# Cross-attention over 12544 keys: the weighted sum with the values stationary in four column groups

## What was changed

- The values are kept in fp32, 16 columns and a one, and are the stationary operand: 17 columns in one of four groups of 32 columns of the array. Successive heads take successive groups.
- The fp32 weights of a head, 128 keys by 128 queries, stream past them. There is one fp32 matmul for a head and a quarter, in place of two bf16 and fp16 ones.
- `weights_lo`, the splits that fill it, and the three-part split of the values are gone.
- VectorE copies projected keys and values out of PSUM, which ScalarE did.
- Each quarter of scores is followed by a half projection and by the weighted sum of the quarter before. Values are projected in the first two quarters of a chunk and keys in the last two.
- The key stacking transfers wait for the copied keys only.
- The sum now stands with the heads' values on the partitions, so it is copied out of PSUM, turned by four transposes and then divided.

```diff
-VP = 3
-VC = VP * HD + 1
-VS = VC + 1
+VC = HD + 1
+CG = 32
...
-        weights_lo = [ssb(f"weights_lo{i}", [P, HH * T], FP16) for i in range(4)]
...
-        v_st = [ssb(f"v_st{i}", [P, KEYT, H, VS], BF16) for i in range(RING)]
-        v_rest = ssb("v_rest", [P, KEYT * D])
+        v_st = [ssb(f"v_st{i}", [P, KEYT, H, VC]) for i in range(RING)]
...
-            if c.has(k - 2 * GC):
-
-
-                sp.wait_ge(s("weights"), Q4 * c.n(k - 2 * GC + 1))
-            else:
-                sp.wait_ge(s("k_hi"), c.n(k + 1))
+            sp.wait_ge(s("k_hi"), c.n(k + 1))
...
-        def pool_values(pool, s, c, k):
-
-            b = c.ring(k)
-            rest = v_rest[:, :].rearrange("p (t h d) -> p t h d", t=KEYT, h=H)
-            pool.wait_ge(s("v_rest"), c.n(k + 1))
-            nc.gpsimd.tensor_tensor(v_st[b][:, :, :, HD:2 * HD], rest,
-                                    zero[:, :].unsqueeze(2).unsqueeze(3).to_broadcast([P, KEYT, H, HD]),
-                                    ALU.add).then_inc(s("v_mid"), 1)
-            pool.wait_ge(s("v_mid"), c.n(k + 1))
-            nc.gpsimd.tensor_tensor(v_st[b][:, :, :, 2 * HD:3 * HD], rest, v_st[b][:, :, :, HD:2 * HD],
-                                    ALU.subtract).then_inc(s("v_ready"), 1)
...
-                    pe.wait_ge(s("v_rest"), c.n(k))
+                    pe.wait_ge(s("v_ready"), c.n(k))
...
             t, half = i // 2, i % 2
             b = c.ring(0)
-            pe.wait_ge(s("weights_lo"), Q4 * c.n(0) + (i + 1))
+            pe.wait_ge(s("weights"), Q4 * c.n(0) + (i + 1))
             if i == 0:
                 pe.wait_ge(s("v_ready"), c.n(1))
-            hi = hi_view(weights_f[i][:, :])
             for h in range(HH):
-                for w in (hi, weights_lo[i][:, :]):
-                    mm = nc.tensor.matmul(o_ps[half][:, h * VS:h * VS + VC], w[:, h * T:(h + 1) * T],
-                                          v_st[b][:, t, half * HH + h, 0:VC], start=False, stop=False,
-                                          skip_group_check=True)
+                row, col = divmod(half * HH + h, Q4)[::-1]
+                mm = nc.tensor.matmul(o_ps[0][CG * row:CG * row + VC, col * T:(col + 1) * T],
+                                      v_st[b][:, t, half * HH + h, :], weights_f[i][:, h * T:(h + 1) * T],
+                                      start=False, stop=False, skip_group_check=True)
             mm.then_inc(s("weighted"), 1)
...
                     pe_scores(pe, s, c, i)
-                    if i < 2 and c.has(AHEAD):
-                        pe_keys(pe, s, c, AHEAD, i)
-                    if i >= 2 and c.has(2):
-                        pe_values(pe, s, c, 2, i - 2)
-
-                    if i == 1 and c.has(-1):
-                        for j in (2, 3):
-                            pe_weighted(pe, s, Chunk(c.u - 1, c.it), j)
-                    if i == 3:
-                        for j in (0, 1):
-                            pe_weighted(pe, s, c, j)
+                    if i < 2 and c.has(2):
+                        pe_values(pe, s, c, 2, i)
+
+                    if i >= 2 and c.has(AHEAD):
+                        pe_keys(pe, s, c, AHEAD, i - 2)
+
+                    if i == 0 and c.has(-1):
+                        pe_weighted(pe, s, Chunk(c.u - 1, c.it), 3)
+                    if i > 0:
+                        pe_weighted(pe, s, c, i - 1)
             chunks(pe, body)
-            for i in (2, 3):
-                pe_weighted(pe, s, Chunk(NCH - 1), i)
+            pe_weighted(pe, s, Chunk(NCH - 1), 3)
...
-                    if i == 1 and c.has(AHEAD):
-                        act_keys(act, s, c, AHEAD)
-                    if i == 3 and c.has(2):
-                        act_values(act, s, c, 2)
...
         def dve_keys(dve, s, c, k):
             b = c.group(k)
+            dve.wait_ge(s("keys"), c.n(k + 1))
+            if c.refills(k):
+                dve.wait_ge(s(f"stack{b}"), 16 * NDMA * (c.fills(k) - 1))
+            nc.vector.tensor_copy(k_hi[b][:, :, c.cols(k)], k_ps3).then_inc(s("k_hi"), 1)
             dve.wait_ge(s("k_hi"), c.n(k + 1))
             nc.vector.tensor_tensor(k_lo[b][:, :, c.cols(k)], k_ps3, k_hi[b][:, :, c.cols(k)].bitcast(F32),
                                     ALU.subtract).then_inc(s("k_lo"), 1)
 
         def dve_values(dve, s, c, k):
             b = c.ring(k)
-            dve.wait_ge(s("v_hi"), c.n(k + 1))
-            if c.has(k - 1):
-                dve.wait_ge(s("v_ready"), c.n(k))
-            nc.vector.tensor_tensor(v_rest[:, :].rearrange("p (t h d) -> p t h d", t=KEYT, h=H),
-                                    v_ps3.rearrange("p t (h d) -> p t h d", h=H), v_st[b][:, :, :, 0:HD],
-                                    ALU.subtract).then_inc(s("v_rest"), 1)
-
-        def dve_weights(dve, s, c, i):
-
-            dve.wait_ge(s("weights"), Q4 * c.n(0) + (i + 1))
-            nc.vector.tensor_tensor(weights_lo[i][:, :], weights_f[i][:, :], hi_view(weights_f[i][:, :]),
-                                    ALU.subtract).then_inc(s("weights_lo"), 1)
+            dve.wait_ge(s("values"), c.n(k + 1))
+            if c.has(k - RING):
+                dve.wait_ge(s("weighted"), Q4 * c.n(k - RING + 1))
+            nc.vector.tensor_copy(v_st[b][:, :, :, 0:HD], v_ps3.rearrange("p t (h d) -> p t h d", h=H))\
+              .then_inc(s("v_ready"), 1)
...
-                    dve_weights(dve, s, c, i)
-                    if i == 1 and c.has(AHEAD):
+                    if i == 1 and c.has(2):
+                        dve_values(dve, s, c, 2)
+                    if i == 3 and c.has(AHEAD):
                         dve_keys(dve, s, c, AHEAD)
-                    if i == 3 and c.has(2):
-                        dve_values(dve, s, c, 2)
             chunks(dve, body)
...
+        def dve_attend(dve, s):
+
+            dve.wait_ge(s("weighted"), Q4 * NCH)
+            nc.vector.tensor_copy(o_sb[:, :], o_ps[0][:, :]).then_inc(s("o_sb"), 1)
+
+        o_turned = s_ps[0][:, 0:512].rearrange("p (h c) -> p h c", c=CG)
+
+        def dve_normalise(dve, s):
+
+            dve.wait_ge(s("o_turned"), 1)
+            nc.vector.reciprocal(rden[:, :], o_turned[:, :, HD]).then_inc(s("rden"), 1)
+            dve.wait_ge(s("rden"), 1)
+            nc.vector.tensor_tensor(xa[:, :, :], o_turned[:, :, 0:HD],
+                                    rden[:, :].unsqueeze(2).to_broadcast([P, H, HD]), ALU.mult)\
+              .then_inc(s("attended"), 1)
+
+        def pe_attend(pe, s):
+
+            pe.wait_ge(s("o_sb"), 1)
+            for n in range(Q4):
+                mm = nc.tensor.transpose(s_ps[0][:, n * T:(n + 1) * T], o_sb[:, n * T:(n + 1) * T], ident)
+            mm.then_inc(s("o_turned"), 1)
...
-            den = [o_ps[half][:, 0:HH * VS].rearrange("p (h c) -> p h c", c=VS)[:, :, VC - 1] for half in range(2)]
-            dve.wait_ge(fast("weighted"), Q4 * NCH)
-            for half in range(2):
-                nc.vector.tensor_scalar(den_ok[:, half * HH:half * HH + HH], den[half], FIN, None, ALU.is_lt)\
-                  .then_inc(epi("den_ok"), 1)
-            dve.wait_ge(epi("den_ok"), 2)
+            dve_attend(dve, fast)
+            dve.wait_ge(fast("o_sb"), 1)
+            nc.vector.tensor_scalar(den_ok[:, :], o_sb[:, :], FIN, None, ALU.is_lt).then_inc(epi("den_ok"), 1)
+            dve.wait_ge(epi("den_ok"), 1)
             nc.vector.tensor_reduce(n_ok[:, :], den_ok[:, :], AX_X, ALU.add).then_inc(epi("n_ok"), 1)
+            dve_normalise(dve, fast)
             dve.wait_ge(epi("all_ok"), 1)
...
-            for half in range(2):
-                parts = o_ps[half][:, 0:HH * VS].rearrange("p (h c) -> p h c", c=VS)[:, :, 0:VP * HD]
-                nc.vector.tensor_reduce(xa[:, half * HH:half * HH + HH, :],
-                                        parts.rearrange("p h (t d) -> p h d t", t=VP), AX_X, ALU.add)\
-                  .then_inc(epi("num"), 1)
-                nc.vector.reciprocal(rden[:, half * HH:half * HH + HH], den[half]).then_inc(epi("num"), 1)
-            dve.wait_ge(epi("num"), 4)
-            nc.vector.tensor_tensor(xa[:, :, :], xa[:, :, :], rden[:, :].unsqueeze(2).to_broadcast([P, H, HD]),
-                                    ALU.mult).then_inc(epi("attended"), 1)
...
```

More of the change, by code:

```diff
@@ L67 @@
 MAXK = 64
-CONST = {"ident": P, "pair": 2, "eye": H, "causal": P, "head": H // KT, "slot": E * EW}
+CONST = {"ident": P, "pair": 2, "eye": H, "causal": P, "head": H // KT, "slot": E * EW, "den_row": 1}
 EARLY = P + 2 + H
@@ L86, in constants @@
         "slot": np.broadcast_to(np.arange(E * EW), (P, E * EW)),
+        "den_row": (r[:, None] % CG == HD),
     }
@@ L129, in perceiver_kernel @@
         rstd = sb("rstd", [P, 1])
-        ones = sb("ones", [P, 1])
         minus_half = sb("minus_half", [P, 1])
-        zero = sb("zero", [P, 1])
-        den_ok = sb("den_ok", [P, H])
+        o_sb = sb("o_sb", [P, 512])
+        den_ok = sb("den_ok", [P, 512])
+        rden = sb("rden", [P, H])
+        xa = sb("xa", [P, H, HD])
```

(44 more changed lines are left out.)

## What the kernel has to compute

```python
def proj(x, W):
    y = jnp.einsum('bse,fe->bsf', x, W)
    return y.reshape(x.shape[0], x.shape[1], NUM_HEADS, HEAD_DIM)
q = proj(xq, Wq)      # xq: 1 x 128 x 256, layer-normed
k = proj(xk, Wk)      # xk = xv = context, 1 x 12544 x 256
v = proj(xv, Wv)
dot = scaling * jnp.einsum('bmhf,bnhf->bhmn', q, k)
attn = jax.nn.softmax(dot, axis=-1)
out = jnp.einsum('bhmn,bnhf->bmhf', attn, v)
return jnp.einsum('bmhf,ehf->bme', out, Wo_hf) + bo
...
x = x + _L0_xattn_ref(_layernorm(x), ctx_1024, ctx_1024, ...)
x = x + _L0_attn_ref(_layernorm(x), ...)
x = x + _L0_ffn_ref(_layernorm(x), ...)
```

## Baseline

| what | value |
|---|---|
| time, median of 3 runs | 482.09 us (482.06 to 482.53) |
| span of the profiled execution | 479.5 us |
| TensorE (PE) busy | 406.4 us, 85% |
| VectorE (DVE) busy | 427.3 us, 89% |
| ScalarE (ACT) busy | 279.9 us, 58% |
| GpSimd (POOL) busy | 290.9 us, 61% |
| last weighted sum | 427.3 us into the span |

### Profiler output for the unedited kernel

The page is one execution under the profiler, slowest core; times in us unless marked ns, Lnnn a source line. Parts: engine busy times, 40 slices in busy tenths (PEclk is TensorE's granted clock), DMA queues, the critical chain, the costliest instruction groups (busy, mean ns, idle before and its releaser), DMA issues.

```text
span 479.5 us, 13640 instructions
## 1 busy us (share of the span) xinstructions
PE 406.4 (85%) x5465; PEld 368.0 (77%) x5467; DVE 427.3 (89%) x371; ACT 279.9 (58%) x359; POOL 290.9 (61%) x170
## 2 busy tenths in 40 slices
PE   7497989888998898899888988998898889747797
PEld 4497979888888797789777987897888878634344
DVE  4947999999999999999999999999999999973622
ACT  3326767766767576568575766675676767530010
POOL 5538567686768676867677676768676866600000
PEclk9858989999989999899999899998998999987999
DMA  5165876449638756577487476674973555009800
GB/s 192 44 155 131 236 170 147 116 102 253 154 83 207 175 135 180 122 168 211 87 234 153 103 203 153 140 206 92 220 189 79 127 133 129 8 5 357 344 2 12
DMA packets 25378, 71.42 MB, mean 149 GB/s; under 512 B 6144, under 2 KB 7040, under 8 KB 23296
## 3 DMA queue, kind: packets, MB, share of 16 engines
q1 hardware_dynamic: 18576, 58.63, 47.7%
q10 hardware_dynamic: 6768, 12.32, 9.4%
HBM read 33.05 MB, written 0.13 MB: 69 GB/s over the span
## 4 chain that ended last, share of the span: by engine, by line
DVE 33%; issue 25%; POOL 21%; PE 13%; ACT 5%; ACTq 2%; DVEq 1%; DMA 1%; POOLq 0%; SPq 0%
DVE weights_lo L715 22%; POOL ctx_lo L397 10%; POOL v_st L405 9%; ACT weights_f L657 5%; DVE v_rest L708 3%; PE k_ps L462 3%; POOL v_st L409 2%; DVE k_lo L700 2%; DVE kst L642 2%; ACTq L334 2%; PE s_ps L1153 2%; PE s_ps L497 1%; PE k_ps L1172 1%; PE s_ps L1106 1%; PE o_ps L511 1%
## 5 line engine op out<-in xcount | busy, mean ns | idle before, releaser
L715 DVE TENSOR_TENSOR weights_lo<-weights_f 128x1024 f16<-128x1024 f32 x196 | 333.3, 1736 | 6.7 <-ACT weights_f L657 4.3
L657 ACT ACTIVATE weights_f<-s_ps 128x1024 f32<-128x1024 f32 x196 | 200.1, 1025 | 124.5 <-POOL ctx_lo L397 67.5
L405 POOL TENSOR_TENSOR v_st<-v_rest,zero 128x512 bf16<-128x512 f32 x49 | 78.5, 1602 | 115.3 <-DVE v_rest L708 115.3
L497 PE MATMUL s_ps<-q_st,kst 128*128 128x256 f32 x784 | 135.6, 297 | 0.2
L497 PEld LDWEIGHTS s_ps<-q_st,kst 128*128 128x128 f32 x784 | 109.1, 195 | 0.9 <-issue 0.4
L397 POOL TENSOR_TENSOR ctx_lo<-ctx_f,ctx_hi 128x512 fp32r<-128x512 f32 x49 | 104.0, 2122 | 9.3 <-ACT ctx_hi L600 9.2
L511 PE MATMUL o_ps<-v_st,weights_f 128*128 128x49 bf16 x1568 | 100.5, 186 | 8.2 <-DVE weights_lo L715 6.8
L409 POOL TENSOR_TENSOR v_st<-v_rest,v_st 128x512 bf16<-128x512 f32 x49 | 97.3, 1987 | 3.8
L511 PEld LDWEIGHTS o_ps<-v_st,weights_f 128*128 128x128 bf16 x1568 | 86.8, 98 | 16.5 <-DVE weights_lo L715 10.8
L511 PE MATMUL o_ps<-v_st,weights_lo 128*128 128x49 bf16 x1568 | 98.4, 184 | 0.0
L462 PE MATMUL k_ps<-ctx_hi,wk_hi 128*128 128x256 f32 x196 | 47.3, 326 | 48.8 <-POOL ctx_lo L397 41.6
(11 more groups left out here) (133 smaller groups left out, 331.8 us busy)
## 6 DMA issues: line engine op xcount, KB each, us to landing
kst<-k_hi SPq DMA_DIRECT2D x192, 128.0 KB, 3.9
m_sb<-in_m SPq DMA_DIRECT2D x16, 1024.0 KB, 5.6
kst<-k_lo SPq DMA_DIRECT2D x96, 128.0 KB, 3.7
ctx_f<-in_ctx_t ACTq DMA_DIRECT2D x47, 256.0 KB, 3.4
wq_sb<-in_wq SPq DMA_DIRECT2D x1, 768.0 KB, 5.7
w_sb<-in_w SPq DMA_DIRECT2D x1, 768.0 KB, 5.3
ctx_f<-in_ctx_t SPq DMA_DIRECT2D x2, 256.0 KB, 4.3
m_sb<-in_wk SPq DMA_DIRECT2D x1, 256.0 KB, 3.0
```

The source lines that it names most:

```text
L405: nc.gpsimd.tensor_tensor(v_st[b][:, :, :, HD:2 * HD], rest, zero[:, :].unsqueeze(2).unsqueeze(3).to_broadcast([P, KEYT, H, HD]), ALU.add) ...
L497: mm = nc.tensor.matmul(s_ps[half][:, j * 2 * T:(j + 1) * 2 * T], kst[b][:, p, key0:key0 + P], q_st[:, p, :, :].rearrange("p a q -> p (a q ...
L657: nc.scalar.activation(weights_f[i][:, :], s_ps[i % 2][:, :], ACT.Exp).then_inc(s("weights"), 1)
L715: nc.vector.tensor_tensor(weights_lo[i][:, :], weights_f[i][:, :], hi_view(weights_f[i][:, :]), ALU.subtract).then_inc(s("weights_lo"), 1)
```

## Forecast, written ahead of the run

TensorE was to replace VectorE as the bound, at 7.0 instead of 8.1 us a chunk: 54 us off over 49 chunks, start-up about 1 us longer, 482 - 54 + 1, about 429 us, between 408 and 460 us.

## Measured

New time over old: 0.9675, so faster.

The kernel after takes 466.33 us (median of 4 runs, 464.34 to 468.31) against 482.07 us before (481.49 to 482.53). The ratio is 0.9675, 95% interval 0.9644 to 0.9706. That is faster, by 15.7 us where 53 us were forecast, and outside the range of 408 to 460 us.

The account below looks back on a forecast made before the run.

Parts of the forecast that it names:

- The bound: Full chunks: VectorE's six operations set 8.1 us a chunk; without the splits TensorE sets 7.0 us, 54 us off over 49 chunks.
- The price of the columns: Weighted sum on TensorE: four 128-column halves together take 0.12 to 0.14 us, sixteen such sets 1.9 to 2.2 us a chunk.
- the fear: Weighted sum: 64 short halves paid singly at 60 ns cost 3.8 us, chunk 8.6 us, kernel about 507 us; slower: chance 0.09.
- bubbles and the clock: TensorE's full chunks: an estimated allowance that raises the chunk from 6.8 us to 7.0 us.
- The end: End of the kernel: stays as long as before, so it adds nothing to the forecast.
- the prediction's 7.0 us: TensorE's chunk: 4.7 us scores and projections, 1.9 to 2.2 us weighted sum, making 6.8 us, then bubbles and clock.

## Review

### Why the prediction was right about the direction and wrong about the size

**The bound, and that it goes.** The prediction said that VectorE's splits of the weights set 8.1 us a chunk and that TensorE would take over. Right. VectorE's busy time fell from 238 to 64 us in 240 us of full chunks, TensorE's rose from 212 to 240 us. With the old matmuls and only half of each split kept, the kernel took 407.5 us, at 6.60 us a chunk: VectorE was what held it. The turned sum did not get a chunk that short, 6.86 us with one burst and 7.77 us with four: the gain comes from relieving VectorE, and four bursts a chunk in column groups took most of it back on TensorE.

**The price of the columns.** An fp32 matmul shows in the trace as two halves, and a burst is a run of the weighted sum's matmuls with nothing else between. The prediction put sixteen fp32 halves of 128 columns in four column groups at 0.48 to 0.56 us a quarter, from the expert layers' rows, and feared that short pieces are paid one by one at 60 ns. Bursts of 16, 32 and 64 halves took 0.56, 1.00 and 1.87 us, so a half costs 27 ns and sixteen cost 0.435 us, less than the estimate. Four column groups do run side by side, with their weight loads hidden, and the fear did not come true.

**The step that failed: the sum had no term for going in and out of the column groups.** It took scores, projections and weighted sum as if they followed each other without loss, plus 0.2 us a chunk for bubbles and the clock. The main cause of the small gain is that each burst of the weighted sum costs 0.325 us beyond its columns: 0.20 us ahead of it, counted from the weight loads, in which no matmul starts, and 0.125 us behind it. Four bursts a chunk make 1.3 us, 64 us over 49 chunks. TensorE's chunk is then 4 x (0.46 + 0.72 + 0.435) = 6.46 us of work and 1.3 us of switches, 7.76 us; measured were 7.77 us. The same matmuls in two bursts a chunk took 433.9 us, in one burst 428.0 us, against 466.3 us in four. That two bursts land within 5 us of the 429 us predicted is luck in part: the two switches left in a chunk (0.65 us) nearly cancel against 0.5 us that the prediction had too much for columns, bubbles and clock. The end, which the prediction left as long, grew a little: from the last piece of the sum to the end of the profiled execution it was 52.2 us before and is 54.1 us after.

**What the cost hangs on.** With the same four bursts in fp32 but on the full array, the gap ahead was gone and 0.02 us were left behind it (416.1 us; that kernel computes something other than the weighted sum). With bf16 in the column groups both gaps stayed, although the pieces were shorter (412.9 us, lower bits left out). So it is neither fp32 nor the shortness of the bursts, but the change between the full array and its column groups. Whether narrow stationary operands would cost the same outside the groups no run shows. The Trainium skill, "TensorEngine Tiling (Array Packing)", Key Properties, states that changing the tiling mode, not just the tile, drains TensorE. The runs here agree in the time: inside a burst, successive groups start 0.007 us apart, and only the change from and to the full array costs, 0.325 us a round trip. That it is a drain, the traces do not say.

**What the trace before held.** The rows that the prediction used come from the expert layers, which use four column groups in bursts of dozens of long matmuls; they gave the rate inside a burst and nothing of its edges. But the same stage shows the edges too. Between two of its bursts stand eight fp32 halves of 128 columns on the full array:

```profile
469.07 0.86 PEld L1165 LDWEIGHTS s_ps<-c_sb,hid 128*128 128x128 f32 x8 [0.41 <-issue]
...
470.10 1.93 PE L1172 MATMUL k_ps<-m_sb,hid_t 128*32 128x256 f32 x32
```

The burst ahead starts at 467.24 and has eight sets of four, 0.216 us each, so its columns end at 468.96. Until the next burst, at 470.10, are 1.14 us, and the eight halves, which start 0.109 us apart, need 0.87 us of it. The profile shows no wait for another engine there, so the round trip costs 0.27 us. By the diff there are four a chunk: 1.1 us in each chunk, or 53 us, that the sum could have had from the trace before and put at nothing.

**A false trail.** After the change the trace names ScalarE's exponential as what scores waited for, 36 us in all. By the code scores wait for the exponential two quarters back; the one named ends just ahead of them because both follow the same rhythm. In the last chunks, where no projections stand between, the next scores start while the exponential is still running, and doing the sum in two bursts takes 32 us off with no exponential less. So it is not the exponential that holds the scores in the full chunks.

**Clock.** The prediction allowed for the granted clock of 0.96 before. With TensorE never idle it is 1.00. So the prediction's 7.0 us had 0.5 us too much for work and clock, and lacked 1.3 us of switches: the difference of the two is the 0.8 us that it missed in each chunk.

### What to carry to other kernels

Column groups give four narrow matmuls for the time of one, but entering and leaving them costs about a third of a microsecond on this kernel. A profile that has such bursts anywhere shows the price at their edges. Count the changes in the order of the program and multiply: here the same work in two bursts instead of four was worth 32 us, more than twice what the whole change gained. Interleaving small pieces to hide waits is only worth it where a wait would else be seen; with an engine busy for all of its time there is none to hide, and larger bursts win until something else runs short (a transfer, and the work left for the end, with one burst a chunk).

### What the runs showed of the hardware that was not expected

- Full array to four column groups and back: 0.20 us ahead (counted from the weight loads) and 0.125 us behind, the same for fp32 and bf16, and the same ahead whether projections or scores come first. In the last stage of the kernel before the round trip was 0.27 us.
- On the full array, fp32r and full fp32 matmuls follow each other with 0.02 us lost or less.
- In column groups an fp32 half with 128 streamed columns costs 27 ns and a bf16 matmul 13 ns, each with a weight load of its own that costs nothing more inside the burst.
- The granted clock of the stretch of full chunks rose from 0.96 to 1.00 when TensorE stopped having idle gaps (the longest before was 2.1 us). With one burst a chunk it was 0.60 from 73.0 to 76.6 us, right behind a wait of 3.2 us, and 1.00 from 100 to 340 us.
- GpSimd's split of the context, the same instruction, took 2254 ns with VectorE busy for 238 of 240 us and 1742 ns with VectorE busy for 157.
